# Transposing W_uk and W_uv apart, W_uv after the fold, in a gated attention and feed-forward kernel

## Chip, cores and metric

The kernel runs on one core of one Trainium2 chip. The metric is the device time of one execution in microseconds (us). TensorE is PE in the profile, with its weight loads as PEld; VectorE is DVE, ScalarE is ACT, GpSimd is POOL, SyncE is SP.

## What is computed

A layer norm of `x` (4 x 256 x 256) feeds a latent cross attention with 16 heads whose result is gated and added to `x`; a second layer norm feeds a feed-forward part with ternary weights, which is gated and added as well. The part that matters here is the attention:

```python
kv_c = kv @ W_kvc                                   # 64 latent columns
q_c = q @ W_dq                                      # 96 columns
q_nope = (q_c @ W_uq).reshape(b, lq, H, HD)         # 16 heads of 128
k_nope = (kv_c @ W_uk).reshape(b, lk, H, HD)
v = (kv_c @ W_uv).reshape(b, lk, H, HD)
scores = (q_nope . k_nope + q_rope . k_rope) * scale
attn = softmax(where(good, scores, NEG))            # good: a window of 8 keys
out = (attn @ v).reshape(b, lq, H * HD) @ W_o
x = x + tanh(g_xattn) * out
x = x + tanh(g_ffn) * ffn(layernorm(x))
```

## The kernel before

**Work.** The kernel never forms `k_nope` or `v`. For each head it folds W_uq and W_uk into one 96 x 64 matrix, and W_uv and W_o into one 64 x 256 matrix; both products contract over the 128 columns of a head, so W_uq, W_uk and W_uv have to be transposed first. All of that is in float32. After this opening, a main loop goes over 8 tiles of 128 tokens with 4 steps each (4 heads in a step). A step has scores, softmax, values and projections for the step after the next one; the feed-forward part of earlier tiles is laid between the steps. The order on each engine is written out by hand, and engines meet at semaphores.

**Loads.** SP issues almost all loads in one list (line 344 is the helper, lines 346 to 370 the list): `x`, the constants, W_uq, then W_uk into partitions 0 to 63 of the tile `wuk_wuv` and W_uv into its partitions 64 to 127 (lines 360 and 361), W_o, the gates, the two feed-forward weights, and the biases b1, g, lb and b2 as the last.

**PE in the opening.** After the inputs are transposed and the latents and keys are made (lines 677 to 738), PE waits for W_uq, W_uk and W_uv and for ACT's last copy of the keys, `kvk_copied` (lines 741 to 744). `transpose_weights(i)` (line 746) then transposes four heads: each W_uq block (96 x 128, line 751) is followed by the W_uk and W_uv blocks of that head at once, as one 128 x 128 transpose (line 752). Earlier, `keys` (line 715) has matmuls of 64 rows (lines 723 and 724) and two transposes of 64 rows (line 728) between the matmuls of 128 rows (lines 692 and 705). `fold(i)` (line 755) multiplies the transposed W_uq and W_uk of four heads. The calls stand in lines 777 to 791: transposes 0 and 1, fold 0, transposes 2, fold 1, transposes 3, the first projection (lines 771 and 774), folds 2 and 3, a small transpose for the mask's width (line 789), and the second projection. Then PE waits for `wide_ready` and for the folds, loads the branch flag (`choose`, line 276) and starts the main loop with the scores of the first two steps (line 849). The product of W_uv and W_o runs inside steps 1 and 2 of the first tile (`prepare_end`, lines 803 to 811).

**ACT in the opening.** For each group of four heads ACT copies the transposed W_uq out of PSUM (line 543) and the transposed W_uk and W_uv into `wukvT` (line 544), a view of the whole of the tile `h`, which the feed-forward part uses later. Then it waits for the two gates and takes their tanh (line 549, `gates_done`). In the main loop it makes the exponentials (line 623), in step 0 and 1 of the first tile also the sums of absolute weights (line 557), and the copy of the transposed probabilities (line 613), on which the values (line 872) wait.

**DVE in the opening.** DVE copies the folds into `wcat`, turns the projections, finds the mask's width, and then waits for `gates_done` and for the loads of b1, b2, g and lb (lines 1271 to 1273). After that it loads the branch flag (line 279) and starts the main loop with the row maximum of the first scores (line 1256).

Of the kernel before, what the change touches and what calls it, by code (L numbers as in the profile page):

```python
# [18 lines left out]
H, HD, R = 16, 128, 64  # L19
KVC, QC = 64, 96  # L20
INNER = 1024
LOOKBACK = 8
P = 128
# [33 lines left out]
def build(nc, x, ctx_kv, itok, g_xattn, g_ffn, W_kvc, W_dq, W_uq, W_qr, W_uk, W_kr, W_uv, W_o,  # L57
# [6 lines left out]
    with ExitStack() as stack:  # L64
        def sb(name, shape, dt=fp32):
            return stack.enter_context(nc.sbuf_tensor(name, shape, dt))

        def ps(name, shape, dt=fp32):
            return stack.enter_context(nc.psum_tensor(name, shape, dt))

        def sem(name):
            return stack.enter_context(nc.semaphore(name))
# [10 lines left out]
        wuk_wuv = sb("wuk_wuv", [P, H, HD])  # L83
        wo = sb("wo", [HD, H, D])
# [7 lines left out]
        wuk = wuk_wuv[0:KVC, :, :]  # L92


        wuqT = sb("wuqT", [HD, 2, 4, QC])
        wcat = sb("wcat", [QC, PAIRS, 2, P])
        wswap = sb("wswap", [QC, PAIRS, P])
        wkr_swap = sb("wkr_swap", [KVC, 2, R])
# [55 lines left out]
        h_mv = sb("h_mv", [P, 2])  # L154
        h_small = sb("h_small", [P, 9])
        h = sb("h", [P, 2, INNER])
        wukvT = h[:, :, :].rearrange("p i (h c) -> p (i h) c", c=P)
        hqT = sb("hqT", [P, IC, P], bf16)
        junk = sb("junk", [P, INNER], bf16)
        ytmp = sb("ytmp", [P, D])  # L160
# [9 lines left out]
        def hs(i):  # L170
# [7 lines left out]
        bank_ff = ps("bank_ff", [P, 2, 512])  # L178

        in_sems = {n: sem("in_" + n) for n in (  # L180
            "x0", "x1", "x2", "ctx0", "ctx1", "ctx2", "seg", "eye", "rope", "wdq", "wkvc", "wkr", "wuq", "wqr0", "wqr1", "wuk", "wuv",
            "wo", "w1", "w2", "b1", "g", "lb", "b2", "gate0", "gate1")}
# [25 lines left out]
        wt_copied = sem("wt_copied")  # L208
        fold_ready = sem("fold_ready")
        fold_copied = sem("fold_copied")  # L210
        m_ready = sem("m_ready")
        m_copied = sem("m_copied")
        wabs_ready = sem("wabs_ready")
# [43 lines left out]
        eye = cst[:, EYE:EYE + P]  # L257
# [4 lines left out]
        def known(v):  # L262
            return isinstance(v, int)
# [64 lines left out]
        def input_banks(b):  # L328

            return bank_score if b % 2 == 0 else bank_ff  # L330

        def fold_bank(i):
            return bank_prob if i % 2 == 0 else bank_lat
# [154 lines left out]
        def _(act):  # L488
# [50 lines left out]
            for i in range(H // 4):  # L539
                act.wait_ge(wt_ready, i + 1)  # L540
                if i >= 2:
                    act.wait_ge(fold_ready, i - 1)
                nc.scalar.copy(wuqT[:, i % 2, :, :], input_banks(i)[:, 0, 0:4 * QC].rearrange("p (h c) -> p h c", h=4))
                nc.scalar.copy(wukvT[:, 4 * i:4 * i + 4, :],
                               input_banks(i)[:, 1, :].rearrange("p (h c) -> p h c", h=4)).then_inc(wt_copied, 1)

            act.wait_ge(in_sems["gate0"], 16)
            act.wait_ge(in_sems["gate1"], 16)
# [126 lines left out]
        def _(pe):  # L675
# [64 lines left out]

            pe.wait_ge(in_sems["wuq"], 16)
            pe.wait_ge(in_sems["wuk"], 16)
            pe.wait_ge(in_sems["wuv"], 16)
            pe.wait_ge(kvk_copied, B)

            def transpose_weights(i):
                banks = input_banks(i)
                if i >= 2:
                    pe.wait_ge(wt_copied, i - 1)
                for j in range(4):  # L750
                    nc.tensor.transpose(banks[:, 0, j * QC:(j + 1) * QC], wuq[:, 4 * i + j, :], eye[0:QC, 0:QC])
                    last = nc.tensor.transpose(banks[:, 1, j * P:(j + 1) * P], wuk_wuv[:, 4 * i + j, :], eye)
                last.then_inc(wt_ready, 1)

            def fold(i):
                pe.wait_ge(wt_copied, i + 1)
                if i >= 2:
                    pe.wait_ge(fold_copied, i - 1)
                for j in range(4):
                    last = nc.tensor.matmul(fold_bank(i)[0:QC, j * KVC:(j + 1) * KVC], wuqT[:, i % 2, j, :], wukvT[:, 4 * i + j, 0:KVC],  # L760
                                            start=True, stop=True)
                last.then_inc(fold_ready, 1)

            def project(f, k):

                s = B + step_no(f, k)
                pe.wait_ge(pair_turned, s)
                src = qcT[:, bass.ds(f * P, P)]
                for j in range(2):
                    for e in range(2):  # L770
                        nc.tensor.matmul(bank_pair[:, (2 * j + e) * P:(2 * j + e + 1) * P], wcat[:, 2 * k + j, e, :], src,  # L771
                                         start=True, stop=True)
                for j in range(2):
                    last = nc.tensor.matmul(bank_swap[:, j * P:(j + 1) * P], wswap[:, 2 * k + j, :], src, start=True, stop=True)  # L774
                last.then_inc(pair_ready, 1)

            transpose_weights(0)
            transpose_weights(1)
            fold(0)
            transpose_weights(2)  # L780
            fold(1)
            transpose_weights(3)
            pe.wait_ge(wcopies, 1)
            pe.wait_ge(fold_copied, 1)
            project(0, 0)
            fold(2)
            fold(3)
            pe.wait_ge(far_ready, 1)
            nc.tensor.matmul(bank_ff[0:1, 0, 0:P], farthest[:, 0:1], eye, start=True, stop=True).then_inc(far_turned, 1)
            pe.wait_ge(fold_copied, 2)  # L790
            project(0, 1)

            pe.wait_ge(wide_ready, 1)
            pe.wait_ge(fold_copied, H // 4)

            def prepare_end(f, k):
                if known(f) and f == 0:
                    if k == 1:  # L800
                        pe.wait_ge(in_sems["wo"], 16)
                        pe.wait_ge(wt_copied, H // 4)
                    if k in (1, 2):
                        for i in (2 * k - 2, 2 * k - 1):
                            if i >= 2:
                                pe.wait_ge(m_copied, i - 1)
                            for j in range(4):
                                hh = 4 * i + j
                                last = nc.tensor.matmul(bank_ff[(j % 2) * KVC:(j % 2 + 1) * KVC, i % 2, (j // 2) * D:(j // 2 + 1) * D],
                                                        wukvT[:, hh, KVC:P], wo[:, hh, :], start=True, stop=True)  # L810
                            last.then_inc(m_ready, 1)
                    if k == 2:

                        pe.wait_ge(wabs_ready, 2)
                        pe.wait_ge(m_copied, H // 4)
                        nc.tensor.matmul(bank_ff[:, 1, 0:2], ones[:, :], wabs[:, :], start=True, stop=True).then_inc(wtot_ready, 1)
# [528 lines left out]
```

## Time and profile before

| what | us |
|---|---|
| median of 3 executions (lowest, highest) | 267.65 (266.58, 271.9) |
| the profiled execution's own time | 266.58 |
| its span, first to last instruction | 264.8 |
| PE busy in the span | 221.6 (84%) |
| DVE busy | 204.2 (77%) |
| ACT busy | 147.4 (56%) |
| POOL busy | 85.4 (32%) |

The mean granted clock of TensorE over the span is 0.94 of full speed. The busy shares are means over an opening of some 43 us, in which the loads fill the DMA engines, the loop over the tiles, and the last tiles' feed-forward part. The change touches the opening, so the rows further down are of that stretch. In a timeline row the first number is the start of the record, the second its length, both in us; records that follow each other are merged, with their count behind an x, and what stands in brackets is the idle time of the engine ahead of it and what ended it.

### The profile page before, as it was taken

What the parts mean: (1) busy time and instruction counts of PE and PEld (TensorE: products, weight loads), DVE (VectorE), ACT (ScalarE), POOL (GpSimd) and SP (SyncE); (2) the same over time, 40 slices, a digit from 0 to 9 for tenths busy, and PEclk for the clock granted to TensorE, in tenths of its full rate; (3) what the DMA queues carried; (4) which work ended last, traced back from release to release, by engine and by line L of the source; (5) the groups of instructions that cost most, each with busy time, mean ns of one, the idle gap of its engine ahead of it and who ended that gap; (6) DMA issues with size and microseconds to landing.
All of it is one profiled execution on the core that took longest, in us unless ns stands there. A gap on an engine that the chain in (4) does not pass through costs nothing.

```text
span 264.8 us, 5090 instructions
## 1 busy us (share of the span) xinstructions
PE 221.6 (84%) x1637; PEld 196.9 (74%) x1644; DVE 204.2 (77%) x510; ACT 147.4 (56%) x327; POOL 85.4 (32%) x126
## 2 busy tenths in 40 slices
PE   1899992989999999799999999999999977934354
PEld 1677981879899899698898898889898966712232
DVE  2694543468969667998999999899989987989871
ACT  2366603634644539554945775495567549859131
POOL 1325441223423323434344333445333340111210
PEclk9999996899999999999999999999999999985557
DMA  6999990000000000000000000000000000000000
GB/s 210 265 217 236 348 375 17 0 0 2 0 2 0 0 4 1 2 1 0 4 20 0 0 19 1 0 0 20 0 0 0 22 0 0 20 0 2 21 20 28
DMA packets 11349, 12.31 MB, mean 46 GB/s; under 512 B 3936, under 2 KB 10336, under 8 KB 11104
## 3 DMA queue, kind: packets, MB, share of 16 engines
q1 hardware_dynamic: 10432, 11.44, 15.3%
q10 hardware_dynamic: 896, 0.61, 0.8%
q8 instruction: 11, 0.18, 0.3%
q14 instruction: 10, 0.08, 0.1%
HBM read 11.00 MB, written 1.05 MB: 45 GB/s over the span
## 4 chain that ended last, share of the span: by engine, by line
DVE 32%; PE 24%; issue 15%; SPq 11%; POOL 6%; DMA 4%; ACT 3%; DVEq 2%; POOLq 0%
SPq L344 11%; DVE qcat L1107 4%; PE bank_ff L891 4%; DMA b_bc<-in_L_ffn_b 4%; POOL h_small L430 3%; PE bank_pair L771 3%; PE bank_lat L872 3%; DVE h L1197 3%; DVE neg_max L1256 3%; DVE turned L1111 3%; PE bank_ff L920 2%; DVE z L1176 2%; DVE h L1166 2%; PE bank_prob L861 2%; DVE lat L1267 2%
## 5 line engine op out<-in xcount | busy, mean ns | idle before, releaser
L404 POOL TENSOR_TENSOR qcat<-qcat,turned 64x256 f32<-64x256 f32 x32 | 23.0, 720 | 106.5 <-DVE turned L1111 106.5
L623 ACT ACTIVATE prob_room<-bank_score,neg_max 128x128 f32<-128x128 f32 x128 | 36.5, 371 | 28.8 <-DVE neg_max L1256 28.5
L872 PE MATMUL bank_lat<-kvc,probT_room 128*128 128x65 f32 (+1 forms) x256 | 32.8, 271 | 3.5 <-ACT probT_room L613 3.5
L849 PEld LDWEIGHTS bank_score<-kcat,qcat 128*128 128x128 f32 x256 | 33.6, 192 | 2.3
L872 PEld LDWEIGHTS bank_lat<-kvc,probT_room 128*128 128x128 f32 x256 | 31.3, 193 | 5.0 <-ACT probT_room L613 5.0
L771 PE MATMUL bank_pair<-qcT,wcat 96*128 96x128 f32 (+1 forms) x256 | 34.8, 280 | 0.0
L849 PE MATMUL bank_score<-kcat,qcat 128*128 128x128 f32 (+1 forms) x256 | 33.7, 275 | 0.0
L1107 DVE TENSOR_TENSOR qcat<-bank_pair,cst 128x512 f32<-128x512 f32 x32 | 21.9, 684 | 14.0 <-PE bank_swap L774 14.0
L771 PEld LDWEIGHTS bank_pair<-qcT,wcat 96*128 96x128 f32 x256 | 32.0, 196 | 0.2 <-DVE wcat L1096 0.2
L604 ACT COPY latT<-bank_lat 128x256 f32<-128x256 f32 x32 | 11.8, 369 | 35.3 <-PE bank_lat L879 35.3
L406 POOL TENSOR_TENSOR qcat<-qcat,turned 64x256 f32<-64x256 f32 x32 | 30.5, 953 | 2.5
L891 PE MATMUL bank_ff<-m_sb,latT 128*128 128x256 f32 x128 | 29.7, 384 | 0.1
L1256 DVE TENSOR_REDUCE neg_max<-bank_score 128x4 f32<-128x512 f32 x32 | 21.9, 685 | 10.3 <-issue 6.5
L891 PEld LDWEIGHTS bank_ff<-m_sb,latT 128*128 128x128 f32 x128 | 23.6, 190 | 3.5 <-DVE z L1176 0.3
L861 PE MATMUL bank_prob<-cst,prob_room 128*128 128x128 f32 x128 | 19.8, 278 | 5.6 <-ACT prob_room L623 5.6
L920 PE MATMUL bank_ff<-cst,h 128*128 128x128 f32 x64 | 12.2, 335 | 12.6 <-DVE h L1166 12.6
L920 PEld LDWEIGHTS bank_ff<-cst,h 128*128 128x128 f32 x64 | 9.2, 172 | 15.5 <-DVE h L1166 15.5
L613 ACT COPY probT_room<-bank_prob 128x512 f32<-128x512 f32 x32 | 18.7, 586 | 2.8 <-PE bank_prob L861 0.3
L774 PE MATMUL bank_swap<-qcT,wswap 96*128 96x128 f32 (+1 forms) x128 | 20.0, 280 | 0.0
L861 PEld LDWEIGHTS bank_prob<-cst,prob_room 128*128 128x128 f32 x128 | 15.2, 143 | 6.1 <-ACT prob_room L623 6.1
L774 PEld LDWEIGHTS bank_swap<-qcT,wswap 96*128 96x128 f32 x128 | 17.3, 196 | 0.0
L1267 DVE TENSOR_TENSOR lat<-bank_lat,rsum 128x256 f32<-128x256 f32 x32 | 13.6, 425 | 3.2
(162 smaller groups left out, 420.8 us busy)
## 6 DMA issues: line engine op xcount, KB each, us to landing
wo<-in_L_xattn_W_o SPq DMA_DIRECT2D x1, 2048.0 KB, 19.2
w_sb<-in_L_ffn_w SPq DMA_DIRECT2D x2, 1024.0 KB, 10.2
out_x<-y SPq DMA_DIRECT2D x8, 128.0 KB, 1.7
wuq<-in_L_xattn_W_uq SPq DMA_DIRECT2D x1, 768.0 KB, 10.9
ctx_all<-in_ctx ACTq DMA_DIRECT2D x2, 256.0 KB, 5.1
x_all<-in_x SPq DMA_DIRECT2D x2, 256.0 KB, 4.8
cst<-in_consts SPq DMA_DIRECT2D x1, 512.0 KB, 7.0
x_all<-in_x SPq DMA_DIRECT2D x1, 512.0 KB, 8.1
```

The source lines that it names most:

```text
L344: sp.dma_start(dst, src).then_inc(in_sems[name], 16)
L406: nc.gpsimd.tensor_tensor(even, even, add_even, ALU.add).then_inc(pair_done, 1)
L623: last = nc.scalar.activation(prob[:, k % 2, j, 0:kts * P], src[:, j, :], ACT.Exp, bias=neg_max[:, k % 2, j:j + 1])
L771: nc.tensor.matmul(bank_pair[:, (2 * j + e) * P:(2 * j + e + 1) * P], wcat[:, 2 * k + j, e, :], src, start=True, stop=True)
L774: last = nc.tensor.matmul(bank_swap[:, j * P:(j + 1) * P], wswap[:, 2 * k + j, :], src, start=True, stop=True)
L849: last = nc.tensor.matmul(bank[:, j * kts * P:(j + 1) * kts * P], qcat[:, k, hh // 2, hh % 2, :], kcat[:, b, hh % 2, 0:kts * P], start=Fal ...
L861: last = nc.tensor.transpose(bank_prob[:, j * P:(j + 1) * P], prob[:, k % 2, j, kt * P:(kt + 1) * P], eye)
L872: last = nc.tensor.matmul(bank_lat[:, j * (KVC + 1):(j + 1) * (KVC + 1)], probT[:, k % 2, kt, j, :], kvc1[:, b * KT + kt, :], start=(kt == ...
L891: last = nc.tensor.matmul(bank_ff[:, 0, 0:D], latT[:, j, :], m_sb[:, j, :], start=(j == 0), stop=(j == PAIRS - 1))
L920: last = nc.tensor.transpose(bank_ff[:, 1 - r, j * P:(j + 1) * P], h[:, slot(c), (4 * r + j) * P:(4 * r + j + 1) * P], eye)
L1107: nc.vector.tensor_tensor(qcat[:, k, :, :, :], bank_pair[:, :].rearrange("p (j e s) -> p j e s", j=2, e=2), cos, ALU.mult)
L1256: nc.vector.tensor_reduce(neg_max[:, k % 2, :], score_banks(k, kts), AX.X, ALU.max, negate=True).then_inc(max_done, 1)
```

## The change

W_uk and W_uv are no longer transposed together. The transposed W_uk goes to a tile of its own, `wukT`, with two buffers of four heads, through transposes of 64 rows and copies of half the width. The wait for the load of W_uv is taken from the start of the weight stage and put after the second projection; there 16 transposes of W_uv (64 rows, partitions 64 to 127) are added, eight into each bank of `bank_ff`, and ACT copies them with two new copies into `wuvT`, a view of the second half of `h`. These copies stand on ACT ahead of the gates' tanh. The product with W_o waits for them in place of the old copies. The loads and their order stay as they are.

```diff
+        wukT = sb("wukT", [HD, 2, 4, KVC])
...
-        wukvT = h[:, :, :].rearrange("p i (h c) -> p (i h) c", c=P)
+        wuvT = h[:, 1, :].rearrange("p (h c) -> p h c", h=H)
...
+        wuvT_ready = sem("wuvT_ready")
+        wuvT_copied = sem("wuvT_copied")
...
                 nc.scalar.copy(wuqT[:, i % 2, :, :], input_banks(i)[:, 0, 0:4 * QC].rearrange("p (h c) -> p h c", h=4))
-                nc.scalar.copy(wukvT[:, 4 * i:4 * i + 4, :],
-                               input_banks(i)[:, 1, :].rearrange("p (h c) -> p h c", h=4)).then_inc(wt_copied, 1)
+                nc.scalar.copy(wukT[:, i % 2, :, :],
+                               input_banks(i)[:, 1, 0:4 * KVC].rearrange("p (h c) -> p h c", h=4)).then_inc(wt_copied, 1)
+
+            for k in range(H // 8):
+                act.wait_ge(wuvT_ready, k + 1)
+                nc.scalar.copy(wuvT[:, 8 * k:8 * k + 8, :],
+                               bank_ff[:, k, :].rearrange("p (h c) -> p h c", h=8)).then_inc(wuvT_copied, 1)
 
             act.wait_ge(in_sems["gate0"], 16)
...
-            pe.wait_ge(in_sems["wuv"], 16)
             pe.wait_ge(kvk_copied, B)
...
                     nc.tensor.transpose(banks[:, 0, j * QC:(j + 1) * QC], wuq[:, 4 * i + j, :], eye[0:QC, 0:QC])
-                    last = nc.tensor.transpose(banks[:, 1, j * P:(j + 1) * P], wuk_wuv[:, 4 * i + j, :], eye)
+                    last = nc.tensor.transpose(banks[:, 1, j * KVC:(j + 1) * KVC], wuk[:, 4 * i + j, :], eye[0:KVC, 0:KVC])
...
-                    last = nc.tensor.matmul(fold_bank(i)[0:QC, j * KVC:(j + 1) * KVC], wuqT[:, i % 2, j, :], wukvT[:, 4 * i + j, 0:KVC],
+                    last = nc.tensor.matmul(fold_bank(i)[0:QC, j * KVC:(j + 1) * KVC], wuqT[:, i % 2, j, :], wukT[:, i % 2, j, :],
...
+            pe.wait_ge(in_sems["wuv"], 16)
             pe.wait_ge(wide_ready, 1)
+            for i in range(H // 8):
+                for j in range(8):
+                    last = nc.tensor.transpose(bank_ff[:, i, j * KVC:(j + 1) * KVC], wuk_wuv[KVC:P, 8 * i + j, :],
+                                               eye[KVC:P, KVC:P])
+                last.then_inc(wuvT_ready, 1)
             pe.wait_ge(fold_copied, H // 4)
...
-                        pe.wait_ge(wt_copied, H // 4)
+                        pe.wait_ge(wuvT_copied, 2)
...
-                                                        wukvT[:, hh, KVC:P], wo[:, hh, :], start=True, stop=True)
+                                                        wuvT[:, hh, :], wo[:, hh, :], start=True, stop=True)
```

## Rows read from the trace of the kernel before

**Rows 1.** Chain of waits, 31 to 46 us: start, duration (us), what.

```profile
32.05 10.07 DMA b_bc<-in_L_ffn_b
...
42.30 0.55 DVEq L279
...
43.32 0.70 DVE neg_max L1256
```

**Rows 2.** Timeline of the weight stage and first scores: start, duration, engine, line, idle before.

```profile
26.25 0.27 PE L751 MATMUL bank_score<-cst,wuq 96*128 96x96 f32 x1 [0.45 <-ACT kvc L514]
...
28.28 0.75 PEld L760 LDWEIGHTS bank_prob<-h,wuqT 128*96 128x96 f32 x8 [0.48 <-ACT h L544]
...
30.46 0.25 PE L751 MATMUL bank_ff<-cst,wuq 96*128 96x96 f32 x1
30.46 0.14 PEld L752 LDWEIGHTS bank_ff<-cst,wuk_wuv 128*128 128x128 f32 x1
30.55 0.27 PE L752 MATMUL bank_ff<-cst,wuk_wuv 128*128 128x128 f32 x1
...
30.66 0.25 PE L751 MATMUL bank_ff<-cst,wuq 96*128 96x96 f32 x1
...
35.32 0.61 PE L774 MATMUL bank_swap<-qcT,wswap 96*128 96x128 f32 x4
...
36.46 1.05 PE L849 MATMUL bank_score<-kcat,qcat 128*128 128x128 f32 x8
...
38.93 1.05 PE L849 MATMUL bank_score<-kcat,qcat 128*128 128x128 f32 x8
```

**Rows 3.** Stretches: busy us PE, PEld, DVE, ACT, POOL (records), granted clock, DMA share, GB/s.

```profile
42.00:42.50 0.50, 0.00 (x0) 0.00 (x0) 0.00 (x0) 0.00 (x0) 0.00 (x0) 0.62 0.00 0
...
48.50:49.00 0.50, 0.50 (x5) 0.50 (x4) 0.04 (x1) 0.50 (x2) 0.00 (x0) 0.55 0.00 0
...
222.00:223.00 1.00, 0.00 (x0) 0.00 (x0) 0.81 (x5) 1.00 (x4) 0.04 (x1) 1.00 0.00 0
```

**Rows 4.** Chain of waits over the first 110 us: PE at both clocks.

```profile
45.24 1.11 PE bank_prob L861 x4
46.36 1.71 PE bank_pair L771 x8
...
53.58 0.89 PE bank_pair L771 x8
```

**Rows 5.** DMA issues (to landing, us), and the issuing line L344 by tensor.

```profile
wuk_wuv<-in_L_xattn_W_uv SPq DMA_DIRECT2D x1, 512.0 KB, 13.1
...
L344 SPq DMA_DIRECT2D wuk_wuv<-in_L_xattn_W_uv x1: 597/597/597, 12.5 to 12.5; - x1
```

**Rows 6.** Timeline where operand heights change (PE, weight loads), and line 728's durations.

```profile
20.89 0.60 PE L692 MATMUL bank_ff<-cst,probT_room 128*128 128x128 f32 x4
...
21.41 0.29 PEld L723 LDWEIGHTS bank_pair<-kcat,wkr 64*128 64x128 f32 x2 [0.17 <-issue]
...
22.38 0.28 PE L728 MATMUL bank_prob<-cst,kcat 64*128 64x64 f32 x2
...
22.59 0.30 PEld L705 LDWEIGHTS bank_lat<-prob_room,wkvc 128*128 128x128 f32 x2
...
L728 PE MATMUL bank_prob<-cst,kcat x8: 216/219/225, 13.6 to 25.6; 64*128 64x64 f32 x8
```

**Rows 7.** Timeline of ACT at the fold's end and entry, and the first values' load.

```profile
30.38 0.59 ACT L544 COPY h<-bank_score 128x512 f32<-128x512 f32 x1
...
32.88 0.20 ACT L549 ACTIVATE tgate<-gates 128x2 f32<-128x2 f32 x1 [0.46 <-DMA gates<-in_g_ffn]
...
45.06 1.93 ACT L557 ACTIVATE w1q<-w_sb 128x2048 bf16<-128x2048 f32 x1
...
46.96 0.60 ACT L613 COPY probT_room<-bank_prob 128x512 f32<-128x512 f32 x1
...
48.50 1.19 PEld L872 LDWEIGHTS bank_lat<-kvc,probT_room 128*128 128x128 f32 x8
```

## Prediction

> **What bounds the kernel now.** I read the chain of waits for the stretch that the change touches first. The tensors of the feed-forward end the opening: the last load of a bias is issued at 32.05 us and lands 10.07 us later. DVE stands behind it, loads the branch flag (0.55 us of an entry that takes 1.2 us in all, 42.12 to 43.32) and starts the first row maximum at 43.32 us [rows 1]. What the engines do ahead of that counts only if it ends later. The timeline of PE comes second. The weight transposes begin at 26.25 us, held by ACT's copy of the keys and not by a load. The last projection ends at 35.32 + 0.61 = 35.93 us, the first scores at 36.46 + 1.05 = 37.51 and the second at 38.93 + 1.05 = 39.98 us [rows 2]. PE then has nothing to do until about 45.2 us. So the opening has 43.3 - 37.5 = 5.8 us of slack for the first scores. Third come the stretches with the granted clock: 2.4 GHz until 42.0 us, half of it from about 42.1, and 2.4 GHz again from about 48.95 us [rows 3]. PE works cold from 45.2 to 48.9 us: eight projection records take 1.71 us there, and 0.89 us one step later [rows 4]. A change to the opening can therefore act in two ways: it can use up the slack, or it can fill PE's gap, so that the clock is held.
>
> **The removed wait.** W_uv is issued at 12.5 us and lands 13.1 us later, at 25.6 us [rows 5]. PE starts at 26.25 behind ACT [rows 2]. The wait on W_uv was over 0.6 us before the last one. Taking it out gives 0.
>
> **The transposes of W_uk.** Sixteen transposes of 128 rows become sixteen of 64 rows, and they alternate with those of W_uq (96 rows) as before. Today a pair takes 30.66 - 30.46 = 0.20 us, and a load leads its matmul by 0.09 us [rows 2]. If the height of the operand did not matter, the smaller ones would cost the same 0.10 us each or less. The trace has one place where heights change. The matmuls of 128 rows end at 20.89 + 0.60 = 21.49 us, and the first weight load of 64 rows starts at 21.41, after 0.17 us in which nothing that the profile shows holds it. In the other direction the last matmul of 64 rows ends at 22.66 and the next load of 128 rows starts at 22.59 us [rows 6]. The pattern stands three times in full. In both directions the load waits until some 0.08 us before the modelled end of the matmul ahead, so the array is emptied; between 96 and 128 rows the next load starts while the matmul ahead still runs [rows 2]. With alternating heights every one of the 32 transposes would pay that: 0.25 - 0.08 + 0.09 = 0.26 us for W_uq, and 0.22 (the 64-column transpose [rows 6]) - 0.08 + 0.09 = 0.23 us for W_uk. I take 0.5 us for a pair, and 16 x 0.3 = 4.8 us more in all; the ends are 0 and 16 x 0.34 (0.17 each way) = 5.4 us. PE also had 0.48 us of idle ahead of the first fold, waiting for ACT [rows 2], which the longer transposes cover. The last projection then ends at 35.9 + 4.8 - 0.5 = 40.2 us.
>
> The Trainium skill, "TensorEngine Tiling (Array Packing)", Key Properties, says that a change of the tiling mode, not of the tile alone, drains TensorE. By that rule the 4.8 us are due; without it the gap in rows 6 could belong to that pair of lines alone, and the sum would be the second rival's.
>
> **ACT's copies in the fold.** Four copies of 512 columns (0.59 us [rows 7]) shrink to 256. The gain lies between 0 and 4 x 0.59 / 2 = 1.2 us of ACT time. PE waits for them once only, and that wait is covered by the transposes above, so I take 0.
>
> **The sixteen transposes of W_uv.** They come after the last projection, all of one height. At 0.10 us each plus one emptying of 0.17 they take 1.8 us; the ends are 16 x 0.06 = 1.0 (the spacing inside the 64-row pair, 0.28 - 0.22 [rows 6]) and 16 x 0.26 = 4.2 us. They end at 40.2 + 1.8 = 42.0 us. The new PE wait on the load of W_uv holds nothing, as that landed at 25.6. Queued behind these transposes are the entry into the main loop, the two scores and the projection between them.
>
> **What waits for them.** ACT has two new copies of 512 columns, the second after the last transpose, and the tanh of the gates is queued behind them: 42.0 + 0.59 + 0.20 [rows 7] + 0.1 for the hand-overs = 42.9 us. DVE waits for that tanh before it waits for the bias loads. So far tanh ran at 32.88 us and the wait was free; now it comes 0.8 us after the last load. DVE's entry takes 1.2 us from there, and the first maximum starts at 44.1 us, 0.8 late. The first scores move by 4.8 - 0.5 + 1.8 = 6.1 us, less 0.3 us of branch that the new transposes cover, so 5.8: they end at 43.3, in time. The second scores end at 45.8 us, where the first transposes of probabilities become due: 45.2 + 0.8 = 46.0. PE has no gap left, and I expect the clock to stay at 2.4 GHz.
>
> **The sum.** Before, the first values' weights are loaded at 48.50 us, when PE is through its cold projections; ACT's copy for them was over by 46.96 + 0.60 = 47.56 us [rows 7]. With everything on ACT 0.8 us later, this copy, which stands behind the 1.93 us sum of absolute weights, ends at 48.36 us, and PE, now warm, is waiting: the values start at 48.4 us. Lost at the start are 0.8 us, given back are 0.9 us, and -0.1 is left. From there the order is the old one. The two waits that replace that on the old copies at the product with W_o are met long before 49 us, and the product has the same shapes. The extra tile takes 2 KB of each partition and no time. No load and no entry of SP's or POOL's queue is moved. The profiled execution took 266.58 us (span 264.8 and 1.8 around it); with -0.1 it is 266.5. It is the lowest of three, and the median is 267.65, so I put the changed kernel's median at 267.6 us.
>
> **Rivals.**
> - A short gap, faster. If the emptying costs only a part (say 0.1 to 0.2 us a pair), the second scores end between 42.5 and 44.5 us, tanh is in time, and DVE starts at 43.32 as before. A full microsecond without PE work passed at 222 us without a fall of the clock [rows 3], so the clock may hold. The values then wait for ACT alone: 47.6 in place of 48.5, a gain of 0.9, 266.7 us. Against it: rows 6 show the whole emptying each time.
> - No emptying. PE comes 1.8 us later at most, the second scores end at 41.8, the gap is 3.4 us and the clock falls as now. All added work is inside the slack: 267.65 us, no change. This is also the case in which the change does nothing of note.
> - The clock falls in the opening, slower. A PE that is emptied 32 times does little in each stretch. For it: the clock fell at 42.1 although PE had worked until 39.98 [rows 3]. Against: no row shows a fall without a gap of over 2 us. If it falls before the last eight transposes, one projection (0.89 us for eight records [rows 4], half as much again for the swapped part, 1.3 in all) and two folds (2 x 0.75 = 1.5 us [rows 2]) run at half speed and cost that much again, with about 0.8 for the transposes: 3.6 us. All of it goes through tanh and DVE's entry, since the slack is already used: -0.1 + 3.6, so 267.6 + 3.6 = 271.2 us. It decides from the moment when the W_uv transposes end after 41.2 us (42.12 less tanh and copy); each microsecond beyond is lost whole.
> - Both at their upper ends, a fall early in the fold and slow transposes: over 5.3 us later, 273 us or more.
>
> **How the numbers follow.** Forecast 0.42 (267.6 us), no emptying 0.15 (267.65), short gap 0.16 (266.7), clock falls 0.21 (271.2), both at their ends 0.05; 0.01 is left for an unnamed gain. The range must hold the first three with the scatter of the runs shown (266.58 to 271.9) and most of the fourth: 265.8 to 271.6 us. A measurement of this kernel can tell about 2%, 5.35 us, from no change. None of the cases reaches that but the last, so faster has 0.02, same 0.91, slower 0.07.
>
> **What would show it.** In the changed kernel, the weight transposes of lines 751 and 752 should be 0.25 us apart in place of 0.10, with the fold's end near 38.5 us; tanh of the gates near 42.7; the first maximum near 44.1; no stretch at half clock near 45 us; the values of the first step at 48.4 us. If the pairs stay at 0.20 us, the emptying is wrong and PE's gap remains. If the granted clock falls between 28 and 40 us, the third rival holds. A wait for W_uv at PE, or a main loop whose steps differ in length from those of before, would make the whole account wrong.

## The result and the profile after

The changed kernel took 273.92 us (median of four executions, 273.74 to 274.13). Against the kernel before it is slower, with a ratio of 1.0256 [1.0233, 1.028]. The forecast was 267.6 us with a range up to 271.6, so both the time and the direction were missed. Medians take in all executions, while ratios here and below leave disturbed ones out. The kernel before was run again beside every group of runs, with medians of 268.4 to 269.1 us; against those the changed kernel loses some 5 us, against the profiled 266.58 us 7.3.

The page of the changed kernel shows where to look. Its first line is the span, then come PE's busy time and the granted clock over the span in 40 slices (each 6.8 us):

```profile
span 272.2 us, 5124 instructions
...
PE 234.8 (86%) x1653; PEld 206.2 (76%) x1660; DVE 204.5 (75%) x510; ACT 147.8 (54%) x329; POOL 85.4 (31%) x126
...
PEclk9999655699999999999999999999999999995557
```

The span grew by 272.2 - 264.8 = 7.4 us, and PE's busy time by 234.8 - 221.6 = 13.2 us; DVE, ACT and POOL kept theirs. The low clock is now in slices 5 to 8, about 27 to 54 us. Windows of half a microsecond give its two ends (columns as in [rows 3]):

```profile
28.50:29.00 0.50, 0.50 (x4) 0.34 (x3) 0.50 (x2) 0.50 (x2) 0.50 (x1) 1.00 1.12 354
29.00:29.50 0.50, 0.50 (x4) 0.26 (x3) 0.23 (x1) 0.13 (x1) 0.50 (x1) 0.60 1.11 350
52.50:53.00 0.50, 0.50 (x4) 0.50 (x4) 0.00 (x0) 0.50 (x4) 0.00 (x0) 0.51 0.00 0
53.00:53.50 0.50, 0.50 (x6) 0.46 (x5) 0.05 (x1) 0.50 (x2) 0.00 (x0) 1.00 0.00 0
```

The granted clock falls from 2.4 to 1.2 GHz at about 29.1 us and comes back at about 53.0. Before, it was low from 42.1 to 48.95 us, while PE had nothing to do or had just resumed [rows 3]. Here PE is busy for the whole 0.50 us of both stretches around the fall. The timeline shows what PE did there and what was late because of it:

```profile
26.56 0.27 PE L758 MATMUL bank_score<-cst,wuq 96*128 96x96 f32 x1 [0.45 <-ACT kvc L517]
...
28.27 0.30 PE L758 MATMUL bank_ff<-cst,wuq 96*128 96x96 f32 x1
28.27 0.14 PEld L758 LDWEIGHTS bank_ff<-cst,wuq 96*128 96x128 f32 x1
...
28.50 0.13 PEld L759 LDWEIGHTS bank_ff<-cst,wuk_wuv 64*128 64x128 f32 x1
28.50 0.27 PE L759 MATMUL bank_ff<-cst,wuk_wuv 64*128 64x64 f32 x1
...
28.70 0.30 PE L758 MATMUL bank_ff<-cst,wuq 96*128 96x96 f32 x1
...
32.36 0.42 PE L758 MATMUL bank_score<-cst,wuq 96*128 96x96 f32 x1
32.71 0.18 PEld L759 LDWEIGHTS bank_score<-cst,wuk_wuv 64*128 64x128 f32 x1 [0.17 <-issue]
32.71 0.37 PE L759 MATMUL bank_score<-cst,wuk_wuv 64*128 64x64 f32 x1
...
33.01 0.42 PE L758 MATMUL bank_score<-cst,wuq 96*128 96x96 f32 x1
...
49.39 0.21 ACT L557 ACTIVATE tgate<-gates 128x2 f32<-128x2 f32 x1
...
51.16 0.69 DVE L1269 TENSOR_REDUCE neg_max<-bank_score 128x4 f32<-128x512 f32 x1 [3.13 <-PE bank_score L862]
...
56.02 0.97 PEld L885 LDWEIGHTS bank_lat<-kvc,probT_room 128*128 128x128 f32 x8
```

A pair of transposes takes 28.70 - 28.27 = 0.43 us at full clock and 33.01 - 32.36 = 0.65 at half, in place of 0.20 [rows 2]. Ten of the sixteen pairs run at half clock. The first row maximum starts at 51.16 us, 7.84 later than before [rows 1], and now PE releases it. The first values start at 56.02, 7.52 later [rows 7]. From there to the end of the span it is 272.2 - 56.0 = 216.2 us, and it was 264.8 - 48.5 = 216.3: the whole loss lies ahead of the first values.

The chain of waits runs through PE alone from 26.56 us to the scores. Its large pieces (start, duration, what), with the fall of the clock behind them, are these:

```profile
30.50 1.47 PE bank_prob L767 x8
...
38.24 2.00 PE bank_pair L778 x8
40.24 0.85 PE bank_swap L781 x4
41.09 1.23 PE bank_prob L767 x8
42.32 1.28 PE bank_lat L767 x8
...
44.11 2.01 PE bank_pair L778 x8
...
46.97 1.90 PE bank_ff L804 x16
...
49.41 1.71 PE bank_score L862 x8
51.12 1.71 PE bank_pair L778 x8
```

The projection (eight records of line 778) takes 2.0 us where the warm one of [rows 4] takes 0.89. The first scores take 1.71 us and end at 49.41 + 1.71 = 51.12 us, where they ended at 37.51 before [rows 2]: 13.6 us later. Of these the old slack of 5.8 us hides a part, and 13.6 - 5.8 = 7.8 us go through to the first maximum.

### The profile page after: what moved, and what is told of

Read it like the earlier page. It is cut to its first block, busy times and chain, and to the rows that moved or that the text cites. A ratio compares the mean times of both kernels' runs of the same rounds, so it can differ in the third digit from the quotient of the medians.

```text
span 272.2 us, 5124 instructions
## 1 busy us (share of the span) xinstructions
PE 234.8 (86%) x1653; PEld 206.2 (76%) x1660; DVE 204.5 (75%) x510; ACT 147.8 (54%) x329; POOL 85.4 (31%) x126
## 3 DMA queue, kind: packets, MB, share of 16 engines
HBM read 11.00 MB, written 1.05 MB: 44 GB/s over the span
## 4 chain that ended last, share of the span: by engine, by line
PE 39%; DVE 34%; issue 14%; POOL 6%; ACT 3%; DVEq 2%; DMA 1%; POOLq 0%; SPq 0%
PE bank_pair L778 5%; DVE qcat L1120 4%; PE bank_ff L904 4%; POOL h_small L433 3%; PE bank_lat L885 3%; DVE h L1210 3%; PE bank_score L862 3%; DVE turned L1124 3%; DVE z L1189 3%; DVE neg_max L1269 3%; PE bank_ff L933 2%; PE bank_swap L781 2%; DVE h L1179 2%; DVE lat L1280 2%; PE bank_prob L874 2%
## 5 line engine op out<-in xcount | busy, mean ns | idle before, releaser
L778 PE MATMUL bank_pair<-qcT,wcat 96*128 96x128 f32 (+1 forms) x256 | 36.7, 290 | 0.0
L862 PEld LDWEIGHTS bank_score<-kcat,qcat 128*128 128x128 f32 x256 | 34.5, 196 | 2.3
L862 PE MATMUL bank_score<-kcat,qcat 128*128 128x128 f32 (+1 forms) x256 | 34.6, 280 | 0.0
L778 PEld LDWEIGHTS bank_pair<-qcT,wcat 96*128 96x128 f32 x256 | 33.6, 205 | 0.5 <-issue 0.4
L781 PE MATMUL bank_swap<-qcT,wswap 96*128 96x128 f32 (+1 forms) x128 | 20.6, 286 | 0.0
L781 PEld LDWEIGHTS bank_swap<-qcT,wswap 96*128 96x128 f32 x128 | 18.0, 204 | 0.0
L1280 DVE TENSOR_TENSOR lat<-bank_lat,rsum 128x256 f32<-128x256 f32 x32 | 13.6, 425 | 3.2
L604 ACT ACTIVATE hqT<-bank_ff 128x512 bf16<-128x512 f32 x16 | 9.6, 604 | 11.2 <-PE bank_ff L933 11.2
```

The source lines that it names most:

```text
L862: last = nc.tensor.matmul(bank[:, j * kts * P:(j + 1) * kts * P], qcat[:, k, hh // 2, hh % 2, :], kcat[:, b, hh % 2, 0:kts * P], start=Fal ...
```

## The experiments

Three theories were set against each other. Theory 1: the alternating heights empty the array, PE loses its clock for it, and the low clock makes the larger part of the loss. Theory 2: transposes of 64 rows make the clock fall by themselves, emptied or not. Theory 3: the late block of W_uv, with its copies and the tanh behind it, is what costs. In e4 and e4b a further rival stands beside them: the emptying is the whole price, and the clock matters little. Matmuls that some kernels add to keep PE busy write to PSUM regions whose content nothing uses; e3 leaves out the transposes of W_uv and works with zeros for it.

**e1_full_height.** The changed kernel with its early transposes of 128 rows again; only the W_uk half is copied, and the late block stays. As these transposes read W_uv too, the wait for its load stands ahead of the weight stage again.

```diff
+            pe.wait_ge(in_sems["wuv"], 16)
             pe.wait_ge(kvk_copied, B)
...
-                    last = nc.tensor.transpose(banks[:, 1, j * KVC:(j + 1) * KVC], wuk[:, 4 * i + j, :], eye[0:KVC, 0:KVC])
+                    last = nc.tensor.transpose(banks[:, 1, j * P:(j + 1) * P], wuk_wuv[:, 4 * i + j, :], eye)
...
-                               input_banks(i)[:, 1, 0:4 * KVC].rearrange("p (h c) -> p h c", h=4)).then_inc(wt_copied, 1)
+                               input_banks(i)[:, 1, :].rearrange("p (h c) -> p h c", h=4)[:, :, 0:KVC]).then_inc(wt_copied, 1)
...
```

> The changed kernel (273.9 us), but W_uk and W_uv are again transposed as one block of 128 rows in the weight stage; only the half of W_uk is copied, and the late block of 16 transposes of W_uv stays. Theory 1 (alternating heights empty the array, and the clock falls for it): no pair takes over 0.22 us, the granted clock stays at 2.4 GHz until PE has nothing to do near 41 us, first maximum near 43.3, 267.1 us (266.3 to 268.0). Theory 2 (transposes of 64 rows by themselves make the clock fall, emptied or not): the same, 267. Theory 3 (the late block with its copies and the tanh behind it is what costs): 270 to 273.

Measured: 269.38 us (264.86 to 270.48), ratio 0.9957 [0.9839, 1.0075]; the median missed the forecast of 267.1 us, but all four executions lie below the changed kernel's lowest, 273.74. In the profiled execution, the 264.86 us, the granted clock is 1.00 from 26 to 50 us. The timeline has the pairs 26.52 - 26.30 = 0.2 us apart, and the maximum starts at 41.79:

```profile
26.30 0.27 PE L759 MATMUL bank_score<-cst,wuq 96*128 96x96 f32 x1 [0.45 <-ACT kvc L517]
26.41 0.28 PE L760 MATMUL bank_score<-cst,wuk_wuv 128*128 128x128 f32 x1
26.52 0.25 PE L759 MATMUL bank_score<-cst,wuq 96*128 96x96 f32 x1
...
41.79 0.69 DVE L1269 TENSOR_REDUCE neg_max<-bank_score 128x4 f32<-128x512 f32 x1 [4.97 <-issue]
...
43.72 0.66 PE L874 MATMUL bank_prob<-cst,prob_room 128*128 128x128 f32 x4 [3.03 <-ACT prob_room L631]
```

That the maximum starts 1.5 us earlier than in [rows 1] is not the edit's doing: in the chain of waits of this execution the last bias load is issued at 30.54 us and lands 10.04 later, at 40.58, 1.54 earlier than there. So PE's gap is 3.03 us in place of 5.26 in the kernel before, and the clock outlasts it. With the early transposes at 128 rows again, the loss of the changed kernel is gone; the late block, the copies and the tanh cost nothing that shows beside the spread of these runs.

**e2_grouped.** The changed kernel with four W_uq and then four W_uk in each group, so 8 changes of height in place of 32.

```diff
                     nc.tensor.transpose(banks[:, 0, j * QC:(j + 1) * QC], wuq[:, 4 * i + j, :], eye[0:QC, 0:QC])
+                for j in range(4):
                     last = nc.tensor.transpose(banks[:, 1, j * KVC:(j + 1) * KVC], wuk[:, 4 * i + j, :], eye[0:KVC, 0:KVC])
```

> The changed kernel with the same instructions, but in each group the four transposes of W_uq (96 rows) come first and then the four of W_uk (64 rows): 8 changes of height in place of 32. Theory 1: about 24 x 0.13 = 3.1 us less of emptying at the full clock, the clock holds, fold's end near 36 us, first maximum 43.3 to 44, 267.3 us (266.3 to 268.5). Theory 2: the clock falls near 29 us as before and stays low, 270 to 272.5. Theory 3: 272 or more.

Measured: 269.39 us (265.48 to 270.36), ratio 1.0008 [0.9906, 1.011]; the median missed theory 1's 267.3 us, and again all four lie below the changed kernel's lowest. In the profiled execution, the 265.48 us, the clock holds; whether it did in the other three, near 270, was not traced. In its timeline, four pairs take 27.51 - 26.67 = 0.84 us, 0.21 for each:

```profile
26.67 0.52 PE L758 MATMUL bank_score<-cst,wuq 96*128 96x96 f32 x4 [0.45 <-ACT kvc L517]
27.12 0.46 PE L760 MATMUL bank_score<-cst,wuk_wuv 64*128 64x64 f32 x4
27.51 0.55 PE L758 MATMUL bank_ff<-cst,wuq 96*128 96x96 f32 x4
```

The 0.23 us that a pair costs more in the changed kernel belong to the change of height, not to the 64 rows.

**e3_no_wuv_block.** The changed kernel without the W_uv transposes and their copies; `wuvT` is set to zero.

```diff
...
+            nc.vector.memset(h[:, 1, :], 0.0).then_inc(wuvT_copied, 2)
...
-            for i in range(H // 8):
-                for j in range(8):
-                    last = nc.tensor.transpose(bank_ff[:, i, j * KVC:(j + 1) * KVC], wuk_wuv[KVC:P, 8 * i + j, :],
-                                               eye[KVC:P, KVC:P])
-                last.then_inc(wuvT_ready, 1)
```

> The changed kernel without the transposes of W_uv and their two copies; the tile that they fill is set to zero at the start, so the product with W_o is made from zeros. Theory 1: the clock falls near 29 us all the same, scores and first maximum 1.9 to 2.2 us earlier than 51.2, 271.8 us (271.2 to 272.4). Theory 3: back to 267 to 268.

Measured: 273.06 us (273.04 to 273.19), ratio 1.0195 [1.015, 1.024]. The clock falls here too, at about 30 us. The first maximum starts at 49.43 us, 1.7 us earlier than in the changed kernel, but only 0.9 of it reaches the end, less than forecast. The added block is the small part of the loss, and theory 3 falls.

**e4_filler.** In groups 1 to 3 of the changed kernel, a matmul of 512 columns (bfloat16) between the two transposes of each pair: 12 in all, behind waits for the constant and the bank that they use.

```diff
                     nc.tensor.transpose(banks[:, 0, j * QC:(j + 1) * QC], wuq[:, 4 * i + j, :], eye[0:QC, 0:QC])
+                    if i >= 1:
+                        nc.tensor.matmul(bank_swap[:, :].rearrange("p (h s) -> p h s", h=4), eye_b[:, :],
+                                         eye_b[:, :].unsqueeze(1).broadcast_to([P, 4, P]), start=True, stop=True)
...
```

> The changed kernel with work added: in the last three groups of weight transposes a bf16 matmul of 512 columns (result unused) stands between each transpose of W_uq and that of W_uk, 12 in all, 0.21 us each at the full clock. The number of changes of height stays at 32. Theory 1 with the clock as the larger part: the clock holds at 2.4 GHz, the emptying stays (0.43 us a pair and 0.21 for the added one), W_uv's transposes end near 44, first maximum near 46 in place of 51.2, 269.5 us (268.3 to 270.8), so faster by 4 although 2.6 us of work are added. If the emptying is the whole price and the clock matters little: slower by 2.6, 276.5. If the clock falls whatever is added: 276 to 279.

Measured: 279.08 us (278.9 to 279.61), ratio 1.0422 [1.0374, 1.0469]. This was a miss. The clock fell at about 30.4 us, after two of the fillers, and stayed low until about 57.7, so the fillers only added work at half clock. The first group had none. Either fillers don't help, or these began too late. The next run tells that apart.

**e4b_filler_all.** The same fillers in all four groups (in group 0 two matmuls of 256 columns each, into another bank).

> The changed kernel (273.9 us) with the added bf16 matmuls in all four groups of weight transposes, from the first pair on: 512 columns between each transpose of W_uq and that of W_uk, 16 times (results unused). The run with them in the last three groups alone lost its clock at 30.3 us, when two of them had run, and never got it back before 57. Theory 1 (the clock is the larger part of the loss, and it falls for want of work in the emptied stretch): the clock holds through the fold; a pair takes 0.65 us, W_uv's transposes end near 44.7, first maximum near 46.7 in place of 51.2, 269.6 us (268.5 to 271), faster by 4 with 3.4 us of work more. Rival (the clock falls for the emptying itself, whatever stands between): falls near 30 again, 279 us or more. Rival (the emptying is the whole price): 277.

Measured: 269.3 us as the median of ten; ratio 1.0031 [0.9997, 1.0065]. Eight executions took 268.9 to 269.8 us, two took 280.4 and 281.0. In the profiled one (269.18 us) the clock stayed at 2.4 GHz throughout the opening. From its timeline:

```profile
29.91 0.30 PE L758 MATMUL bank_ff<-cst,wuq 96*128 96x96 f32 x1
30.05 0.38 PE L764 MATMUL bank_swap<-eye_b 128*128 128x512 bf16 x1
30.36 0.28 PE L766 MATMUL bank_ff<-cst,wuk_wuv 64*128 64x64 f32 x1
30.57 0.30 PE L758 MATMUL bank_ff<-cst,wuq 96*128 96x96 f32 x1
...
43.17 1.22 PE L813 MATMUL bank_ff<-cst,wuk_wuv 64*128 64x64 f32 x16
...
46.18 0.69 DVE L1278 TENSOR_REDUCE neg_max<-bank_score 128x4 f32<-128x512 f32 x1 [1.88 <-PE bank_score L871]
```

A pair now takes 30.57 - 29.91 = 0.66 us, 0.22 more than without the filler. All 32 changes are still there, PE does 16 x 0.22 = 3.5 us more, and the first maximum starts 51.16 - 46.18 = 5.0 us earlier than in the changed kernel. Less the fillers it would be 46.18 - 3.5 = 42.7 us, an estimate, ahead of the 43.32 of the kernel before. So at full clock the emptying and the late block lie inside the old slack, and the emptying is not the whole price. At full clock it is the tanh that DVE waits for last, as the prediction had it. The timeline has the first scores, and the chain of waits the tanh behind the copies of W_uv:

```profile
44.65 1.05 PE L871 MATMUL bank_score<-kcat,qcat 128*128 128x128 f32 x8
```

```profile
44.99 0.13 ACT tgate L557
...
46.18 0.70 DVE neg_max L1278
```

The scores end at 44.65 + 1.05 = 45.70 us, and DVE's entry behind the tanh is through at 46.18. (The timeline row of the maximum above names the scores, the last semaphore event ahead of it; DVE was still in its entry.)

**e5_tanh_first.** The changed kernel with the gates' tanh ahead of the two copies of W_uv.

> The changed kernel with the tanh of the gates moved ahead of the two copies of W_uv on ACT. In the changed kernel the tanh ends at 49.6 us, DVE's entry of 1.2 us is through by 50.8, and the first scores end at 51.1: the scores are last, by 0.3 us. So no change, 273.9 us (273.5 to 274.2). If the tanh behind the copies is on the path, as the prediction had it: 273.0 or less.

Measured: 275.37 us (274.42 to 276.42), ratio 1.0283 [1.0197, 1.0369]. The tanh runs at 39.25 us in place of 49.39, and the first maximum still starts at 51.49, when the first scores are there (49.74 + 1.71 = 51.45). With the low clock the tanh is not on the path. In this execution the weight stage began 0.34 us later (26.90 in place of 26.56), which is the 0.33 us by which the maximum is later. Why two of the four executions took 276.3 and 276.4 us stays unexplained.

**e6_bias_late.** The kernel before, with DVE's waits for the last four loads moved from ahead of the loop to their first use, in step 1 of the third tile. It measures what the slack of [rows 1] had hidden.

```diff
-            for name in ("b1", "b2", "g", "lb"):
-                dve.wait_ge(in_sems[name], 16)
...
+                        if known(f) and f == 2 and k == 1:
+                            for name in ("b1", "b2", "g", "lb"):
+                                dve.wait_ge(in_sems[name], 16)
                         if k == 1 and there(f, 2):
                             first_product(f - 2)
```

> The kernel before (267.1 us in its undisturbed runs) with DVE's waits for the loads of b1, g, lb and b2 moved from ahead of the main loop to the first use of b1, in the third tile. This tests that the bias loads were what the opening waited for, and PE's gap what let the clock fall: first maximum at 37.6 in place of 43.3, no gap at PE, the clock at 2.4 GHz from the opening to the tail, values of the first step at 42.1 in place of 48.5; 260.8 us (259.8 to 262.5), and the runs lie closer together. If the wait for the weights of the feed-forward part takes its place: 263 to 265.

Measured: 261.93 us (260.43 to 262.6), ratio 0.9761 [0.9678, 0.9844]. The first maximum starts at 38.45 us in place of 43.32 and the first values at 42.74 in place of 48.50; the clock stays at 2.4 GHz between. The wait for the biases had cost the kernel before some 5 us, and PE's clock with it: without the gap behind the wait, the clock did not fall.

**e7_grouped_bias_late.** e2 with e5's and e6's edits, which leaves no slack to hide a loss.

> The changed kernel with its weight transposes grouped by height, the tanh ahead of the copies of W_uv, and the bias waits moved as in the run above. Nothing hides the opening now, so the 16 transposes of W_uv and the 8 changes of height show: first maximum near 39.2, 262.2 us (261 to 263.5), about 1.4 slower than the kernel before with the bias waits moved. If the late block is free even so: 261.

Measured: 271.06, 271.21, 261.87 and 271.37 us, too far apart for a ratio. The profile is of the 271.06. Its windows show a fall with only eight changes of height:

```profile
28.00:29.00 1.00, 1.00 (x8) 1.00 (x9) 0.87 (x2) 0.75 (x2) 1.00 (x1) 0.63 1.10 348
...
48.00:49.00 1.00, 1.00 (x7) 0.91 (x6) 0.28 (x1) 1.00 (x2) 0.00 (x0) 0.63 0.00 0
```

The clock falls at about 28.3 us and is back at about 48.7, and the first maximum starts at 46.16. This missed the forecast of 262.2 us. The same kernel in 261.87 us is 9.2 to 9.5 us faster than in the other three, with a mean granted clock of 0.94 in place of 0.90: that is what one such fall costs when nothing hides it. With eight changes of height the clock can fall or hold.

**e9_full_height_bias_late** (e1 with the same edits) and **e11_bias_late_again** (e6 once more) ran beside each other:

> The changed kernel with transposes of 128 rows in the weight stage (no change of height there), the late block of W_uv kept, the tanh ahead of its copies and the bias waits moved, so that nothing hides what the opening costs. Theory 1 (changes of height and the emptying that they bring make the clock fall in the opening): all executions keep it, 262.2 us (261 to 263.5), the late block costs at most 1.5 against the kernel before with the bias waits moved (261.9). Rival (the opening of any of these kernels loses the clock in some executions, by the moment at which it starts): part of the executions near 270, as with the grouped transposes (three near 271, one at 261.9).

> The kernel before with the bias waits moved, once more, for its scatter and its lead: 261.8 us in all executions (260.4 to 263), ratio to the kernel before 0.976 (0.97 to 0.982). If its opening can lose the clock as well, one or more executions at 269 to 271.

Measured: e9 261.56 us (261.29 to 262.52, six executions), ratio 0.982 [0.9725, 0.9915]; e11 261.2 us (260.25 to 262.19, six), ratio 0.9805 [0.9707, 0.9903]. The first maximum and the first values, in the timeline of e9:

```profile
35.64 1.21 PE L804 MATMUL bank_ff<-cst,wuk_wuv 64*128 64x64 f32 x16
...
38.20 0.69 DVE L1269 TENSOR_REDUCE neg_max<-bank_score 128x4 f32<-128x512 f32 x1 [1.43 <-PE bank_score L862]
...
42.49 0.97 PEld L885 LDWEIGHTS bank_lat<-kvc,probT_room 128*128 128x128 f32 x8 [0.29 <-ACT probT_room L621]
```

and in that of e11:

```profile
37.45 0.69 DVE L1256 TENSOR_REDUCE neg_max<-bank_score 128x4 f32<-128x512 f32 x1 [0.59 <-PE bank_score L849]
...
41.74 0.97 PEld L872 LDWEIGHTS bank_lat<-kvc,probT_room 128*128 128x128 f32 x8 [0.29 <-ACT probT_room L613]
```

The late W_uv block costs 0.75 us of path at the start (the block itself is 1.21 us) and 0.4 us of the median, less than the spread of either. In e11 the maximum is 43.32 - 37.45 = 5.9 us earlier than in [rows 1], which is about the whole of the slack (e6's opening had begun 0.9 us later). e11 is the fastest of all kernels here: the kernel before with four waits moved.

**e10_grouped_filler_bias_late** (e7 with four of the fillers in each group) and **e12_fill_ahead** (e7 with four of them only ahead of the weight stage):

```diff
+            pe.wait_ge(consts_made, 1)
+            for e in range(4):
+                nc.tensor.matmul(bank_score[:, 0, :].rearrange("p (h s) -> p h s", h=4), eye_b[:, :],
+                                 eye_b[:, :].unsqueeze(1).broadcast_to([P, 4, P]), start=True, stop=True)
             pe.wait_ge(kvk_copied, B)
```

> The run with grouped transposes and moved bias waits (271 us where the clock fell at 28.3 us, 261.9 where it did not), with four added bf16 matmuls of 512 columns in each of the four groups (results unused, 16 x 0.22 = 3.5 us of work). If the clock falls for want of work in the weight stage: it holds in all executions, 265 us (264 to 266.5), faster by 6 than without the added work where that lost its clock. If it falls all the same: 275 or more.

> The run with grouped transposes and moved bias waits, with four added bf16 matmuls of 512 columns (results unused) in one place alone, ahead of the weight stage, where PE waits 0.45 us for ACT's copy of the keys; they take 0.9 us and end 0.5 us after that copy. If the fall at 28.3 us came from the little work just ahead of and at the start of the stage: the clock holds in all executions, 262.5 us (261.5 to 264). If the stage itself has too little work: still near 271 in most.

Measured: e10 265.35 us (264.75 to 266.84, ten executions), ratio 0.9951 [0.9902, 1.0001]; e12 262.0 us (261.72 to 262.57, six), ratio 0.9834 [0.9741, 0.9927]. Neither has an execution near 271: with work in the stage, or ahead of it while PE waits for ACT, the clock held with eight changes of height, in all 16 executions by their times. e7 had run on another chip, which is a difference that these runs do not rule out.

**e13_after_bias_late** (e5 with e6's edit: 32 changes and no waits on biases) and **e14_after_fill_ahead** (e13 with e12's four matmuls ahead):

> The changed kernel as it is (32 changes of height), with the tanh ahead of the copies of W_uv and the bias waits moved to the first use. Theory: in the changed kernel PE's opening is the path and the bias loads (landed at 42.3) are not, so moving their waits brings nothing: 273.9 us (273.4 to 275). If the bias waits or the tanh still held part of it: 270 or less.

> The run above with four added bf16 matmuls of 512 columns ahead of the weight stage alone (results unused), which held the clock in all executions where the transposes were grouped by height. If the emptied stage itself has too little work: the clock falls all the same, only later, near 31 to 33 us, 271 to 274.5. If the thin start of the stage was what let it fall: it holds, 264.5 us (263.5 to 266), the grouped run with the same addition (262.0) and 24 more changes of height at 0.13 us.

Measured: e13 275.63 us (274.77 to 276.63), ratio 1.0326 [1.0225, 1.0428]; e14 273.14 us (273.0 to 274.55), ratio 1.0239 [1.014, 1.0337]. In e13 the first maximum starts at 51.52 us, no earlier than in e5, so in the changed kernel the bias loads hold nothing any more; the time is above the forecast of 273.9 us, as e5's is. The windows of e14:

```profile
32.00:33.00 1.00, 1.00 (x6) 0.65 (x5) 0.00 (x0) 0.00 (x0) 0.00 (x0) 0.90 1.10 348
33.00:34.00 1.00, 1.00 (x7) 0.91 (x6) 0.00 (x0) 0.75 (x2) 0.00 (x0) 0.50 1.10 376
...
49.00:50.00 1.00, 1.00 (x7) 1.00 (x6) 0.05 (x1) 0.00 (x0) 0.00 (x0) 0.57 0.03 8
```

The fall comes later, at about 32.8 us in place of 30.1 in e13, and it comes all the same: what went ahead moves it, and the stage with 32 changes still loses the clock. e14 and e12 have the same instructions and differ in the order of the transposes alone, 32 changes of height or 8, and e12 is 273.14 - 262.0 = 11.1 us faster. So the alternation decides here and not the 64 rows, which is against theory 2. The two ran on different chips, but kernels with 32 changes lost the clock on each of the three chips used (e3, e5, e13).

## Why the prediction was wrong

**The step that failed** is "PE has no gap left, and I expect the clock to stay at 2.4 GHz", and with it the sum of -0.1 us. It took a gap of PE as the only cause of a fall, from [rows 3]. The clock fell with no gap on the chain, in the middle of the transposes. The likeliest case was 267.6 us; what happened is the mechanism of the third rival, "the clock falls in the opening", and its sign, a fall between 28 and 40 us.

**That rival was sized too small.** It gave 3.6 us for the low clock and 271.2 us for the time. It had the clock low for one projection, two folds and some transposes. It was low from 29.1 to 53.0 us, over ten pairs, four folds, two projections, the W_uv block and the first scores. Worked out from the timeline and the chain above against the durations at full clock, the 13.6 us that the first scores lost are:

| term | us |
|---|---|
| emptying at full clock: 16 x (0.43 - 0.20) | 3.7 |
| ten pairs at half clock: 10 x (0.65 - 0.43) | 2.2 |
| four folds: 5.45 in all, in place of 4 x some 0.7 | 2.7 |
| two projections: 2 x 2.85, in place of 2 x (0.89 + some 0.45) | 3.0 |
| W_uv block: 1.2 of new work (as in e9) and 0.7 of low clock | 1.9 |
| mask and first scores: 0.54 + 1.71, in place of some 0.22 + 0.89 | 1.1 |
| later start, less the idle time now covered, and what the estimates leave | -1.0 |

The low clock makes 2.2 + 2.7 + 3.0 + 0.7 + 1.1 = 9.7 us of it, in line with the 9.2 to 9.5 us between e7's executions. Without it the first scores would end some 13.6 - 9.7 = 3.9 us later than before; e4b less its fillers has 45.70 - 3.5 - 37.51 = 4.7. Both are estimates, and both lie inside the 5.8 us of slack. Priced at 9.7 us, the rival would have given 267.6 + 9.7 = 277.3 us by the prediction's own sum. That is 3.4 us above what was measured, mainly because the prediction let the emptying and the block use up the whole slack ahead of it (5.8 us against some 3.9), and added to a median 1.1 us above the profiled execution. The fourth rival, a fall early in the fold with the slowest transposes, said 273 us or more and had a chance of 0.05. Its time and its early fall are what came; the slow transposes are not, as the emptying cost 3.7 us at full clock and not 5.4.

**The emptying** was right in kind and nearly in size: 0.5 us for a pair was forecast, 0.43 measured at full clock. In both directions the next load starts some 0.07 us before the modelled end of the matmul ahead (28.50 against 28.27 + 0.30), as was read from [rows 6]. The 0.17 us of idle from there is not the price, though: ahead of a 64-row load the trace has 0.09 us at full clock (28.27 + 0.14 to 28.50) and 0.17 only at half (32.71). The Trainium skill, "TensorEngine Tiling (Array Packing)", Key Properties, says that changing the tiling mode drains TensorE; the trace agrees, and e2, with 0.21 us for a pair when the heights are grouped, separates the change of height from the height.

**The W_uv block** was put at 1.8 us. It takes 1.2 at full clock (e4b, e9) and 1.90 at half. **The removed wait** was worth nothing, as forecast: PE still began behind ACT's copy of the keys, at 26.56 us. **The tanh** was forecast to be the last thing DVE waits for. At full clock it is, by 0.5 us (e4b: 46.18 against 45.70). With the low clock the first scores were last instead, by 0.3 us. **The slack** of 5.8 us was read rightly, and the loss beyond it went through whole, 13.6 - 5.8 = 7.8. The 0.9 us to be given back shrank to 0.3 (7.84 at the first maximum, 7.52 at the values). **The rest of the loop** kept its length.

**The range** failed by the same step: its upper end followed the rival's 271.2 us. The evidence against that rival was that no row showed a fall without a gap. The trace of before has no stage of that kind, so its silence was weak evidence, and a chance of 0.26 for both cases with a fall, with so low a price, was too small.

**What stays open.** Why the clock held in one execution of e7 and fell in three, and in which executions of e1, e2 and the kernel before (264.8 to 271.9 us over all runs) it fell, was not traced. Part of that scatter is when the last bias load lands: 40.58 us in the profile of e1 and 42.12 in that of the kernel before. That the two executions of e4b at 280 and 281 us lost the clock is likely, not shown: their mean granted clock is 0.89 and 0.90, and 0.94 or more in the others. That it is the little work in the emptied stage that counts, and not the change of height as such, is argued from the runs with fillers; how little is too little was not measured.

## What to carry to other kernels

Before small matmuls of different operand heights are laid in turn, look in the trace for what a change of height costs and group them by height: here 32 changes cost 0.23 us a pair at full clock, and the clock on top of it. Grouping took the cost of the pairs away, but not the risk to the clock (e7). A stage of short matmuls that empty the array can cost more through the clock of what follows it than by its own length, so price such a fall over every matmul until PE is seen back at full clock. And look at what a slack waits for before filling it: the 5.8 us of slack here were four loads that are needed two tiles later, and moving their waits gave 5 to 6 us by the ratios of e11 and e6.

## What the runs showed of the hardware

In the changed kernel the granted clock fell at 29.1 us with PE busy in each stretch of the profile since 26.56 us, and no idle time of over 0.17 us in the weight loads of these pairs. The last idle time of PE, 0.45 us, had ended at 26.56; the kernel before has the same 0.45 us there and kept its clock until 42.1. The Trainium skill, "TensorE: Matmul & The Clock Gate", HAM oscillation, ties lost clock to idle gaps of PE; here the measurement differs, as a PE that the profile shows as busy lost it too. In e1 a gap of 3.03 us left the clock at 2.4 GHz, and in the kernel before it fell in one of 5.26 us. In the changed kernel it came back only at 53.0 us, though folds, projections and scores ran in a row from 38 us on. The outcome can differ between executions of one kernel (by times and mean clocks, e7: one of four held; e4b: eight of ten). In each of the six kernels with 32 changes and no filler in all four groups (the changed kernel, e3, e4, e5, e13, e14), every execution was at or above 273.0 us and the profiled one lost the clock. In 16 executions with transposes of 128 rows and late bias waits (e6, e9, e11), the highest took 262.6 us.
